# Attention: where the attention rows are split, and who copies the first turned group

## What was changed

`split_attention` moves from VectorE's program to GpSimd's, for both sequences of a pair. On GpSimd the split of a comes ahead of the piece of expert weights, and the split of b between the root of the norm and the next gather. The copy of turned group 0 moves from ScalarE to VectorE, where it stands in the place that each split had. VectorE's `norm_attention` now waits until the previous split has read `attn`.

```diff
--- before.py
+++ after.py
@@ -285,6 +285,14 @@
             pool.wait_ge(eps_added, pair + 1)
             nc.gpsimd.tensor_tensor(rstd[:], var_eps[:], minus_half[:], ALU.pow).then_inc(rstd_ready, 1)
 
+        def split_attention(n):
+            pool.wait_ge(attn_normed, n + 1)
+            need(pool, out_done, n)
+            nc.gpsimd.tensor_copy(attn_r[:, 0, :], attn[:]).then_inc(attn_hi, 1)
+            pool.wait_ge(attn_hi, n + 1)
+            nc.gpsimd.tensor_tensor(attn_r[:, 1, :], attn[:], attn_r[:, 0, :].bitcast(F32),
+                                    ALU.subtract).then_inc(attn_lo, 1)
+
         def split_piece(i):
 
             at = bass.ds(i * PIECE, PIECE)
@@ -308,9 +316,11 @@
         gather(2)
 
         def body(i, roots=True, gathers=True):
+            split_attention(2 * i)
             split_piece(i)
             if roots:
                 root(i + 2)
+            split_attention(2 * i + 1)
             if gathers:
                 gather(i + 3)
 
@@ -552,15 +562,8 @@
             dve.wait_ge(attn_done, n + 1)
             nc.vector.tensor_copy(recip_rows[:], attn_ps[:, D:2 * D]).then_inc(recip_rows_out, 1)
             dve.wait_ge(recip_rows_out, n + 1)
+            need(dve, attn_lo, n)
             nc.vector.tensor_tensor(attn[:], attn_ps[:, 0:D], recip_rows[:], ALU.mult).then_inc(attn_normed, 1)
-
-        def split_attention(n):
-            dve.wait_ge(attn_normed, n + 1)
-            need(dve, out_done, n)
-            nc.vector.tensor_copy(attn_r[:, 0, :], attn[:]).then_inc(attn_hi, 1)
-            dve.wait_ge(attn_hi, n + 1)
-            nc.vector.tensor_tensor(attn_r[:, 1, :], attn[:], attn_r[:, 0, :].bitcast(F32),
-                                    ALU.subtract).then_inc(attn_lo, 1)
 
         def low_a(pair):
             dve.wait_ge(a_hi, pair + 1)
@@ -607,7 +610,8 @@
             dve.wait_ge(turned, 4 * n + g + 1)
             need(dve, attn_done, n)
             nc.vector.tensor_copy(probs_T[:, 4 * g:4 * g + 4, :],
-                                  turn_ps[1][:].rearrange("p (j q) -> p j q", j=4)).then_inc(turn_odd_out, 1)
+                                  turn_ps[g % 2][:].rearrange("p (j q) -> p j q", j=4)
+                                  ).then_inc(turn_odd_out if g % 2 else turn_even_out, 1)
 
         def low_x(pair):
             dve.wait_ge(x_turned, pair + 1)
@@ -661,6 +665,7 @@
         mask_scores(0, 2)
         norm(1)
         mask_scores(0, 3)
+        copy_turned(0, 0)
 
         def body(i, first=False, following=True, after=True):
             a, b, before = 2 * i, 2 * i + 1, 2 * i - 1
@@ -685,7 +690,7 @@
                 ln_spread(nc, dve, ln, 0)
 
             norm_attention(a)
-            split_attention(a)
+            copy_turned(b, 0)
             copy_turned(b, 1)
             if following:
                 mask_scores(b + 1, 0, 1)
@@ -703,7 +708,8 @@
             norm_attention(b)
             if after:
                 norm(i + 2)
-            split_attention(b)
+            if following:
+                copy_turned(b + 1, 0)
             if following:
                 mask_scores(b + 1, 3)
 
@@ -784,7 +790,6 @@
 
         def body(i, following=True, after=True):
             a, b = 2 * i, 2 * i + 1
-            copy_turned(a, 0)
             exponents(a, 2)
             if following:
                 high_x(i + 1)
@@ -796,7 +801,6 @@
                 high_q(i + 1)
             exponents(b, 1)
 
-            copy_turned(b, 0)
             exponents(b, 2)
             exponents(b, 3)
             if after:
```

## The program it belongs to

```python
h = W[x] + 2.0 * (A[x] @ B)                      # 64 x 128 x 256
n = layernorm(h)
q, k, v = (n @ Wq.T, n @ Wk.T, n @ Wv.T)         # 16 heads of 16 channels
scores = q @ k.T / sqrt(16), masked above the diagonal
attn = softmax(scores) @ v
h = h + attn @ Wo.T
h = h + experts(layernorm(h))                    # shared expert + 4 of 16 routed ones
```

## Baseline

| | before |
|---|---|
| median of 3 executions | 1394.13 us (1393.66 to 1398.01) |
| profiled execution | 1390.96 us, span 1389.1 us |
| TensorE busy, 200 to 400 us | 195.10 us of 200 |
| VectorE busy, 200 to 400 us | 186.86 us |
| ScalarE busy, 200 to 400 us | 178.67 us |
| GpSimd busy, 200 to 400 us | 57.94 us |
| granted TensorE clock, 200 to 400 us | 1.00 |
| L560 VectorE, high part of the attention rows | 289 ns each |
| L562 VectorE, low part of the attention rows | 425 ns each |
| L609 VectorE, copy of a turned group | 685 ns each |
| L732 ScalarE, copy of a turned group | 592 ns each |
| L759 ScalarE, high part of the queries | starts at 403.66 us, 0.60 us |
| L405 TensorE, the eight turns in the other half of the pair | start at 410.22 us, 1.04 us |
| L553 VectorE, start of normalising b; product at | 415.08 us; 415.95 us |
| L286 GpSimd, root of the norm | 415.25 to 415.97 us |

### Profiler output for the unedited kernel

The page is one execution under the profiler, slowest core; times in us unless marked ns, Lnnn a source line. Parts: engine busy times, 40 slices in busy tenths (PEclk is TensorE's granted clock), DMA queues, the critical chain, the costliest instruction groups (busy, mean ns, idle before and its releaser), DMA issues.

```text
span 1389.1 us, 37309 instructions
## 1 busy us (share of the span) xinstructions
PE 1327.8 (96%) x11044; PEld 1141.8 (82%) x11044; DVE 1087.6 (78%) x4792; ACT 945.3 (68%) x3316; POOL 597.9 (43%) x690
## 2 busy tenths in 40 slices
PE   4999999999999999999799999999999999999996
PEld 3888888888888888887588888887888888888885
DVE  4999999999999999999587777778766556655563
ACT  3898889889888988888555545655545545545453
POOL 4233233223323322331135454445547876665565
PEclk9999999999999999999899999999999999999999
DMA  1110011011000101100012222222346766666664
GB/s 57 27 27 18 22 27 27 15 26 26 19 22 27 27 14 26 27 19 14 9 51 98 86 74 86 86 81 79 104 101 120 133 119 109 104 107 103 108 104 64
DMA packets 66865, 83.11 MB, mean 60 GB/s; under 512 B 10192, under 2 KB 59760, under 8 KB 66544
## 3 DMA queue, kind: packets, MB, share of 16 engines
q0 software_dynamic: 32384, 47.29, 17.7%
q1 hardware_dynamic: 34288, 33.43, 8.6%
HBM read 33.94 MB, written 46.74 MB: 58 GB/s over the span
## 4 chain that ended last, share of the span: by engine, by line
PE 41%; issue 3%; POOL 2%; DMA 2%; DVE 1%; ACT 1%; POOLq 0%; ACTq 0%; SPq 0%; DVEq 0%
PE gate_ps L1216 10%; PE gate_ps L1144 6%; PE out_ps L1156 6%; PE up_ps L1144 6%; PE out_ps L1240 5%; DMA out<-silu,xs 2%; POOL out L1039 2%; PE up_ps L1229 2%; PE misc_ps L1103 1%; PE misc_ps L1110 1%; PE aux_ps L1202 1%; PE misc_ps L1202 1%; PE aux_ps L1126 1%; PE aux_ps L1117 0%; DMA xs<-expert_rows 0%
## 5 line engine op out<-in xcount | busy, mean ns | idle before, releaser
L725 ACT ACTIVATE probs<-probs,neg_max 128x128 f32<-128x128 f32 x1024 | 396.5, 391 | 24.0 <-DVE recip L543 17.2
L1039 POOL DMA_INDIRECT out<-silu,xs x140 | 216.9, 1549 | 132.1 <-ACT silu L1681 105.1
L535 DVE CUSTOM_DVE_ANT_0 probs<-scores_ps,mask 128x128 f32<-128x128 f32 x1024 | 228.2, 281 | 11.1 <-issue 10.1
L725 ACT ACTIVATION_READ_ACCUMULATOR probs<-probs,neg_max 128x1 f32 x1024 | 194.7, 190 | 0.0
L1216 PE MATMUL gate_ps<-ffn_hi,xT 128*128 x560 | 193.1, 405 | 0.2 <-DVE xT L1538 0.2
L286 POOL TENSOR_TENSOR rstd<-var_eps,minus_half 128x2 f32<-128x2 f32 x32 | 23.2, 725 | 385.0 <-DVE var_eps L592 385.0
L405 PE MATMUL turn_ps<-ident,probs 128*128 128x128 f32 x1024 | 148.6, 278 | 5.5 <-ACT probs L725 3.0
L405 PEld LDWEIGHTS turn_ps<-ident,probs 128*128 128x128 f32 x1024 | 113.3, 142 | 25.6 <-issue 25.1
L1681 ACT ACTIVATE silu<-out_ps 128x256 f32<-128x256 f32 x140 | 53.8, 384 | 112.8 <-DMA out<-silu,xs 92.6
L394 PE MATMUL scores_ps<-kT,qT 32*128 32x256 f32 x1536 | 124.2, 293 | 6.5 <-issue 5.5
L1216 PEld LDWEIGHTS gate_ps<-ffn_hi,xT 128*128 128x128 f32 x560 | 105.3, 188 | 21.2 <-issue 0.4
(11 more groups left out here) (203 smaller groups left out, 3573.5 us busy)
## 6 DMA issues: line engine op xcount, KB each, us to landing
xs<-expert_rows SPq DMA_DIRECT2D x140, 132.0 KB, 2.4
out<-h SPq DMA_DIRECT2D x16, 512.0 KB, 4.4
piece<-in_ffn_w SPq DMA_DIRECT2D x32, 144.0 KB, 2.1
out<-silu,xs POOLq DMA_INDIRECT x140, 3.9
expert_rows<-later_rows,slot_int POOLq DMA_INDIRECT x80, 2.4
probs<-in_attn_w SPq DMA_DIRECT2D x1, 1024.0 KB, 5.3
first_rows<-in_lora_a,idx_pair POOLq DMA_INDIRECT x64, 2.4
first_rows<-in_emb,idx_pair POOLq DMA_INDIRECT x64, 2.8
```

The costliest lines, as they stand in the source:

```text
L535: last = nc.vector.tensor_tensor_reduce(probs[:, 4 * g + j, :], scores_ps[g][:, j * P:(j + 1) * P], mask[:], 1.0, NEVER, ALU.add, ALU.min, ...
L725: last = nc.scalar.activation(probs[:, j, :], probs[:, j, :], ACT.Exp, bias=neg_max[:, j:j + 1], scale=-1.0, accum_out=sums[:, j:j + 1])
L1039: nc.gpsimd.indirect_dma_start(out=out_d, out_offset=at, in_=silu[:, t % 2, D:2 * D], in_offset=None, compute_op=ALU.add).then_inc(result_ ...
```

## Expected

TensorE was taken to bound the attention stage: 32 x 0.5 = 16 us for the even sequence's later split, less 1.5 us, with nothing or little from the other moves, gave 1408.5 us; range 1398 to 1415 us in 8 cases of 10.

## Timing with the edit

Run time went up by 2.1%.

| | before | after |
|---|---|---|
| median | 1393.89 us (1391.82 to 1398.01) | 1424.26 us (1422.57 to 1426.86) |
| ratio | 1 | 1.0213 (95% interval 1.0191 to 1.0235) |
| one pair of sequences, mid-stage | 20.22 us | 21.17 us |
| first expert turn (L1103, L1107) starts at | 679.84 us | 709.21 us |
| ScalarE busy, 200 to 400 us | 178.67 us | 161.26 us |

The kernel became 30 us slower. The attention stage ends 29.4 us later (709.21 - 679.84), which is nearly the whole loss, and it is spread over the stage: mid-stage each pair takes 0.95 us longer. The pair is measured from one start of the normalisation of x to the next; from the first of them to the last the loss is 27.0 us (14.67 to 638.85 us before, 14.66 to 665.85 us after), and the end of the stage behind the last one adds 2.4 us.

A forecast was written before the change was run, and what follows sets the result against it.

The forecast's parts named there:

- That TensorE sets the pace and a wait is paid once in each pair: Attention stage: TensorE works almost without a gap, so a wait once per pair of sequences is paid 32 times.
- The even sequence's split ends later on GpSimd, 0.5 us, 16 us in all: Even sequence, before the output projection: GpSimd's slower steps and handovers end the split 0.5 us later, 32 x 0.5 = 16 us.
- The 1.5 us taken off: Deduction of 1.5 us because waits for the low part of x may take up some of the even sequence's delay.
- For the odd sequence nothing: Odd sequence: normalisation and its turns lie between, GpSimd is free, the split ends at about 417.3 as before; no cost.
- ScalarE's relief brings little: ScalarE loses 0.59 us per sequence, but the exponentials come behind the copy of the queries, which waits for TensorE; little returns.
- the rival of 1384 us: Exponentials start earlier, eight turns take 1.04 us instead of 1.36, hiding the later split: 10 us faster; over 0.3% faster: 0.09.
- VectorE's exchange of a split for a copy costs nothing: VectorE gives up 0.71 us of split work and takes a copy of 0.69 us: no effect on the time.

## Review

### Why the prediction was wrong

The main cause of the 30 us, shown: GpSimd's split of the odd sequence's rows begins at the same moment as VectorE's normalisation of x for a later pair, and the two instructions of that normalisation, which read and write SBUF alone, then take 1.36 us in place of 0.73. TensorE's turns of x wait for them: 16.8 us over the 29 pairs between 60 and 690 us, near 0.6 us in each. With only this half of the change in place the kernel took 1411.08 us against 1391.71 before it, 19.4 us of the loss; with only the even sequence's half it took 1402.6 us, the other 10.9 us. With the kernel before left as it was and an idle cast and subtraction of the same size given to GpSimd at that moment, it took 1409.95 us, 18.2 us more, with the same 1.36 us; with the idle work moved beside the masks it took 1393.93 us, no change clear of the noise.

**That TensorE sets the pace and a wait is paid once in each pair** was right. The pair grew from 20.22 to 21.17 us, and the attention stage, with its 32 pairs, ends 29.4 us later.

**The even sequence's split ends later on GpSimd, 0.5 us, 16 us in all:** right, and the delay itself was nearly that. GpSimd took 0.40 and 0.72 us where 0.39 and 0.72 had been scaled from its 288-column steps, the split ended 1.27 us after the normalised rows were there, where it had been 0.79, and the output projection, without slack in front of it, started 0.47 us later (median). What came out smaller is the price: with this half alone the pair grew by 0.39 us, and the kernel took 1402.6 us, 10.9 us over the kernel before, because TensorE makes up 0.09 us until the scores of the next sequence. What gives way there was not traced. **The 1.5 us taken off** for waits that would swallow part of the delay was thus right in direction, but the place was not: 0.09 us in each of 32 pairs is about 3 us, while the wait for the low part of x, which was named, fell only from 6.3 to 5.7 us.

**"For the odd sequence nothing" was the step that failed.** It was put at 0 us and cost 19.4 us with this half alone. The argument counted only the path through the split: product, cast, subtraction, projection. That path behaved as said: the split ends 1.27 us after its rows are there on GpSimd, where it was 1.45 us on VectorE behind the normalisation of x (medians), and in the kernel after the projection no longer waits for it (its first weights load at 434.82 us, in step with the turns of x at 434.43 us). What it left out is what GpSimd's work does to the VectorE instruction that runs at the same time. The durations in the profile of VectorE's own line, 421 ns on average before and 716 ns after, are the trace of it. In the kernel before, the first weights of the turns of x already waited 0.16 us for the normalisation, so what it grows by is paid in full: with the odd sequence's half alone the turns of x come 0.62 us later behind the scores in front of them, the key projection behind them comes 0.06 us sooner, and the pair is 0.56 us longer.

The two normalising instructions end 0.15 us after GpSimd's cast and 0.15 us after its subtraction, each one held until its neighbour was done, though alone it takes 0.41 us, while GpSimd's two steps keep the length that they have beside VectorE's copies from PSUM (0.40 and 0.72 us). This fits, in all but the order of the two, what the Trainium skill, "SBUF — State Buffer", section "Who interferes with whom", describes: VectorE and GpSimd share one pair of SBUF ports, an instruction such as tensor_scalar may take it in a two-port mode, and "the other **fully blocks** (not throttle)". The section also says that whichever issues first gets the pair. The starts in the rows don't show that order: VectorE's stand about 0.01 us ahead of GpSimd's in all 29 pairs, and yet it is VectorE that ends late. By that section a VectorE instruction outside those modes with at most one SBUF input doesn't contend; the traces agree, since the masks, with the scores from PSUM and only the mask from SBUF, stayed at 281 ns beside the same idle work, and the copies from PSUM beside the even sequence's split at 0.68 us. That it is this port, and not another thing shared by the two engines, is argued from the fit of rule and rows; the runs show the overlap as the cause, not the wire. Nor is the mode seen: the normalisation's 0.41 us is nearer to the 425 ns of VectorE's subtraction of two SBUF operands than to the 289 ns of its cast.

The trace of the kernel before held the case already. At the last normalisation of the stage, where GpSimd has no more rows to gather, its split of the expert weights fell beside it, in this timeline of the kernel before:

```profile
638.80 0.41 POOL L292 CAST ffn_hi<-piece 128x288 fp32r<-128x288 f32 x1
638.85 1.38 DVE L599 TENSOR_SCALAR xn<-h,mean_var,rstd 128x256 f32<-128x256 f32 x2
...
639.29 0.79 POOL L294 TENSOR_TENSOR ffn_lo<-piece,ffn_hi 128x288 fp32r<-128x288 f32 x1
...
640.29 0.66 PE L349 MATMUL misc_ps<-ident,xn 128*128 128x128 f32 x4 [0.61 <-DVE xn L599]
```

The normalisation took 1.38 us there, and the turns of x waited 0.61 us. It happened once, so it hid in the mean (421 against a median of 411 ns, with a longest of 950 ns).

**"ScalarE's relief brings little"** was right, and so the rival of 1384 us, in which ScalarE's relief hides the later split, was not near. The eight turns still take 1.36 us, and ScalarE's waits for the turned groups went from 33.9 to 43.5 us and for the turns of x from 0.7 to 31.7 us. **"VectorE's exchange of a split for a copy costs nothing"** also held: with the even sequence's half alone, where this exchange is in, TensorE runs as before (within 0.02 us) up to the projection that GpSimd's later split holds up, and its waits for that split are 14.0 us. In the whole change TensorE's wait for the low part of x doubled, from 6.3 to 12.1 us, at no cost: the odd sequence's projection, in front of it, no longer waits for its split and starts 0.25 us sooner behind the turns of x, so TensorE only comes to that wait sooner. With the idle work beside the normalisation, where the split is still on VectorE, this wait is 1.6 us and the pair as long.

### What to carry to other kernels

When work goes to GpSimd, look for what VectorE runs at that moment: a normalisation with its source and result in SBUF was held until GpSimd's instruction was done (two of them took 1.36 us in place of 0.73), while masks and copies that read PSUM were not. So, as far as these runs go, put GpSimd's SBUF work beside VectorE's PSUM work, and check the delayed engine's own successors, not only those of the work that moved. Before moving it, look for the longest instance of each VectorE line, not its mean; here one long instance beside a GpSimd instruction had shown what every pair would pay. And relieving an engine whose waits are for the bottleneck only lengthened those waits here.

### What the runs showed of the hardware

- GpSimd's and VectorE's times for the same work, 128 x 256 fp32: cast 394 against 289 ns, subtraction of two SBUF operands 723 against 425 ns.
- Not every overlap with the normalisation costs. In the kernel before, GpSimd's copy of two indices (0.17 us) lies beside its start, and the pair of instructions takes 0.73 us.
- GpSimd is not always the one that goes free. The same copy takes 174 ns in the kernel before, where it comes behind the root of the norm, and 0.24 us (median) after the change, where it comes behind the subtraction and beside the end of the delayed normalisation; with the idle work beside the normalisation it takes 0.33 us, where VectorE's cast of the split follows at that moment. This is read off the rows and was not tried by itself.
